# A graph network on one core: SyncE fetches 64 of a round's 4096 rows by register-addressed row transfers

### What does this kernel compute?

```python
def _gcn_layer(x, W, b, src, dst, n_nodes):
    h = x @ W
    norm = dinv[src] * dinv[dst]            # dinv = rsqrt(degree + 2)
    agg = segment_sum(h[src] * norm[:, None], dst)
    return agg + h * (2.0 * dinv * dinv)[:, None] + b

g = relu(_gcn_layer(x, W1, b1)); g = relu(_gcn_layer(g, W2, b2))
x = _layernorm(x + g)
x_l = x @ W_l.T + b_l
out = segment_sum(x_l[src], dst) / max(deg, 1)[:, None] + x @ W_r.T
x = _layernorm(x + out)
```

### What does the change do?

The last gather of each round takes 64 rows. The other 64 rows of that chunk are fetched by SyncE, with one plain transfer each, whose source row number is in a register. The registers are loaded 16 at a time from a small tile that SyncE reloads once a round. SyncE begins a round when TensorE has left all eight slots of the round before, and spreads the transfers over the first seven slots, between the refills of `src_slot`. TensorE waits for all of them before the last slot.

```diff
+TAIL = 64
+TAIL_REGS = 16
...
+        tail_rows = sb("tail_rows", [1, TAIL], i32)
...
+            sp.dma_start(tail_rows[:, :], src_tail[0:1, :]).then_inc(tail_loaded, 16)
...
+            tail_row = [sp.alloc_register(f"sp_tail_row{q}") for q in range(TAIL_REGS)]
             for layer in range(3):
+                sp.wait_ge(table_stored[layer], 16 * (len(pieces) if layer == 0 else TILES + RES))
...
                         n = sp.snap(base + r * BODIES + i + 1)
+                        last = SLOTS - 1
+                        sp.wait_ge(tail_loaded, n * 16)
+                        stand_alone(sp)
+                        sp.wait_ge(split_free, n * SLOTS)
+                        stand_alone(sp)
                         for s in range(SLOTS):
+                            for q in range(TAIL * s // last, min(TAIL * (s + 1) // last, TAIL)):
+                                if q % TAIL_REGS == 0:
+                                    sp.load(tail_row, tail_rows[0:1, q:q + TAIL_REGS])
+                                row = sp.snap(tail_row[q % TAIL_REGS], min_val=0, max_val=n_nodes - 1)
+                                at_row = P - TAIL + q
+                                sp.dma_start(rows[at_row:at_row + 1, last, (CHUNKS - 1) * D:CHUNKS * D],
+                                             table[layer][bass.ds(row, 1), :]).then_inc(tail_fetched[layer], 16)
 
                             sp.wait_ge(gathered[s], n * (16 * CHUNKS))
                             sp.dma_start(src_slot[:, s, :], src[:, bass.ds(i * BODY + BODY + s * CHUNKS, CHUNKS)])\
                               .then_inc(src_loaded[s], 16)
+                        sp.dma_start(tail_rows[:, :], src_tail[bass.ds(i + 1, 1), :]).then_inc(tail_loaded, 16)
...
                             for c in range(CHUNKS):
+                                own = P - TAIL if s == SLOTS - 1 and c == CHUNKS - 1 else P
                                 pool.indirect_dma_start(
-                                    rows[:, s, c * D:(c + 1) * D], None, table[layer],
-                                    bass.IndirectOffsetOnAxis(ap=src_slot[:, s, c:c + 1], axis=0))\
+                                    rows[0:own, s, c * D:(c + 1) * D], None, table[layer],
+                                    bass.IndirectOffsetOnAxis(ap=src_slot[0:own, s, c:c + 1], axis=0))\
                                     .then_inc(gathered[s], 16)
...
                             pe.wait_ge(onehot_made, n + (s + 1))
+                            if s == SLOTS - 1:
+                                pe.wait_ge(tail_fetched[layer], (r * BODIES + i + 1) * (16 * TAIL))
```

More of the change, by code:

```diff
@@ L26, with gnn_program @@
 SELF_LOOP_W = 2.0
-def gnn_program(nc, n_nodes, x, src, dst, dst_groups, w1, b1, w2, b2, wl, bl, wr, out):
+def gnn_program(nc, n_nodes, x, src, src_tail, dst, dst_groups, w1, b1, w2, b2, wl, bl, wr, out):
     fp32 = mybir.dt.float32
@@ L187, in gnn_program @@
         gathered = [sem(f"gathered{s}") for s in range(SLOTS)]
+        tail_loaded = sem("tail_loaded")
+        tail_fetched = [sem(f"tail_fetched{n}") for n in range(3)]
         hi_made = sem("hi_made")
@@ L325, in _ @@
                               .then_inc(src_loaded[s], 16)
+                        sp.dma_start(tail_rows[:, :], src_tail[bass.ds(i + 1, 1), :]).then_inc(tail_loaded, 16)
+            sp.wait_ge(tail_loaded, sp.snap(passes * (3 * BODIES * 16) + 16))
             for s in range(SLOTS):
@@ L999 @@
         "src_cols": np.concatenate([src_cols, src_cols[:, :BODY]], axis=1),
+        "src_tail": np.concatenate([src_cols[P - TAIL:, BODY - 1::BODY], src_cols[P - TAIL:, BODY - 1:BODY]], axis=1).T,
         "dst_cols": dst_all.reshape(-1, P).T,
```

### Where does the old version spend its time?

One profiled execution on the slowest core, in us unless ns is written; L12 is line 12 of the kernel. 1 busy time (PEld: TensorE's weight loads), 2 busy tenths in 40 slices (PEclk: granted clock), 3 DMA queues, 4 the chain that ended last, 5 costly groups with the idle time before them and its releaser, 6 DMA issues.

```text
span 3398.6 us, 70103 instructions
## 1 busy us (share of the span) xinstructions
PE 3148.9 (93%) x9820; PEld 1694.5 (50%) x9821; DVE 1785.3 (53%) x5065; ACT 1657.9 (49%) x2513; POOL 2376.9 (70%) x2508
## 2 busy tenths in 40 slices
PE   8399999999999979999999989978999999999999
PEld 8244444444444435454445445534555555555554
DVE  8644444444444435555555555544555555555554
ACT  0144555555545434555545555534555555555554
POOL 0277777777777757777777777747777777777772
PEclk9999999999999989999999999989999999999999
DMA  4777777777777767888887888857777777777773
GB/s 162 278 226 234 235 235 235 235 235 236 235 234 236 226 189 238 245 256 249 249 248 243 248 248 249 250 187 222 230 236 235 231 238 231 232 229 232 227 222 110
DMA packets 357061, 783.24 MB, mean 230 GB/s; under 512 B 137457, under 2 KB 137586, under 8 KB 356296
## 3 DMA queue, kind: packets, MB, share of 16 engines
q0 software_dynamic: 199680, 654.47, 63.8%
q10 hardware_dynamic: 55824, 102.78, 8.6%
q1 hardware_dynamic: 100792, 19.61, 3.0%
HBM read 725.26 MB, written 51.38 MB: 229 GB/s over the span
## 4 chain that ended last, share of the span: by engine, by line
PE 49%; POOL 28%; issue 14%; DMA 4%; ACT 2%; ACTq 1%; DVE 1%; POOLq 1%; DVEq 0%; PEldq 0%
POOL rows L361 28%; PE agg_ps L916 20%; PE prod_ps L861 8%; PE agg_ps L913 6%; PE agg_ps L914 5%; PE prod_ps L865 5%; DMA rows<-table,src_slot 3%; PE turn_ps L833 2%; PE turn_ps L877 1%; ACT part_hi L509 1%; PE agg_ps L885 1%; PE turn_ps L875 1%; DMA table<-rows 1%; PE agg_ps L895 0%; ACT hi_ps L506 0%
## 5 line engine op out<-in xcount | busy, mean ns | idle before, releaser
L361 POOL DMA_INDIRECT rows<-table,src_slot x2496 | 2369.8, 949 | 964.3 <-issue 926.2
L506 ACT ACTIVATE hi_ps<-rows 128x512 fp32r<-128x512 f32 x1248 | 707.3, 593 | 1266.8 <-DMA rows<-table,src_slot 837.8
L916 PE MATMUL agg_ps<-rows,whole_hot 128*128 128x512 f32 x2496 | 1201.0, 604 | 0.0
L767 DVE TENSOR_TENSOR part_lo<-rows,hi_ps 128x512 fp32r<-128x512 f32 x1248 | 800.9, 681 | 640.0 <-ACT hi_ps L506 638.5
L913 PE MATMUL agg_ps<-part_hi,onehot 128*128 128x512 f32 x1248 | 661.0, 530 | 173.9 <-ACT part_hi L509 156.0
L916 PEld LDWEIGHTS agg_ps<-rows,whole_hot 128*128 128x128 f32 x2496 | 482.5, 193 | 368.6 <-issue 312.1
L509 ACT ACTIVATE part_hi<-rows 128x1024 fp32r<-128x1024 f32 x624 | 649.5, 1041 | 0.0
L761 DVE TENSOR_SCALAR onehot<-window,dst_rel 128x128 fp32r<-128x128 bf16 x1248 | 318.6, 307 | 602.6 <-issue 492.5
L914 PE MATMUL agg_ps<-part_lo,onehot 128*128 128x512 f32 x1248 | 499.9, 401 | 0.0
L913 PEld LDWEIGHTS agg_ps<-part_hi,onehot 128*128 128x128 f32 x1248 | 239.1, 192 | 407.1 <-issue 378.5
L761 DVE TENSOR_SCALAR whole_hot<-window,dst_rel 128x128 f32<-128x128 bf16 x1248 | 316.3, 304 | 0.0
(11 more groups left out here) (112 smaller groups left out, 1835.6 us busy)
## 6 DMA issues: line engine op xcount, KB each, us to landing
rows<-table,src_slot POOLq DMA_INDIRECT x2496, 3.8
mine<-table ACTq DMA_DIRECT2D x147, 256.0 KB, 4.4
table<-z ACTq DMA_DIRECT2D x98, 256.0 KB, 4.2
pair<-x_rows ACTq DMA_DIRECT2D x49, 256.0 KB
y_rows<-z ACTq DMA_DIRECT2D x49, 256.0 KB
src_slot<-src_cols SPq DMA_DIRECT2D x632, 2.0 KB, 3.2
rows<-x_rows SPq DMA_DIRECT2D x3, 2048.0 KB, 19.9
table<-rows ACTq DMA_DIRECT2D x3, 2048.0 KB, 15.6
```

The costliest lines, as they stand in the source:

```text
L361: pool.indirect_dma_start(rows[:, s, c * D:(c + 1) * D], None, table[layer], bass.IndirectOffsetOnAxis(ap=src_slot[:, s, c:c + 1], axis=0))\
L506: act.activation(hi_ps[:, (s * PAIRED + c) % HI_BANKS, :], rows[:, s, c * D:(c + 1) * D], ACT.Copy).then_inc(hi_ps_made, 1)
L767: dve.tensor_tensor(part_lo[:, s % SPLIT, c * D:(c + 1) * D], rows[:, s, c * D:(c + 1) * D], hi_ps[:, (s * PAIRED + c) % HI_BANKS, :], ALU ...
L916: last = pe.matmul(to, hot, rows[:, s, c * D:(c + 1) * D], start=False, stop=False)
```

### How long did it take before?

| | us |
|---|---|
| median of three runs (3402.98 to 3407.68) | 3404.96 |
| the profiled execution, its own time | 3400.64 |
| its span | 3398.6 |
| TensorE busy | 3148.9 (93%) |
| GpSimd busy, 2496 gathers | 2376.9 (70%) |
| VectorE busy | 1785.3 (53%) |
| ScalarE busy | 1657.9 (49%) |

### What happened to the run time?

The edit cost 8.4% of the run time.

The kernel with the change takes 3690.58 us (median of 4 runs, 3686.18 to 3693.72), against 3405.54 us for the kernel before on the same chip: a ratio of 1.0836, 95% interval 1.0818 to 1.0855. It is 285 us slower, or 3.7 us for each of its 78 rounds on average.

A forecast was written before the change was run, and what follows sets the result against it. Gathers were taken to pace layers 0 and 1, TensorE layer 2. With SyncE's loop fitting at 37 us against 40.0, the shorter gather's 18 to 23 us, less a little for disturbed DMA, gave 3405 - 17 = 3388 us, range 3372 to 3560.

The forecast's parts named there:

- What bounds the kernel: Rounds of 32 gathers, one every 1.25 us, pace layers 0 and 1 at 40.0 us a round; TensorE paces layer 2.
- The gain: Halving one gather per round saves 0.35 to 0.45 us, 18 to 23 us over 52 rounds; nothing in layer 2.
- The loop: SyncE waits for TensorE to leave slot 7, TensorE for all rows: 37 us against 40.0, so it just fits.
- Rows: SyncE's row transfers with register work take 0.40 us each, 26 us per round of 64.
- Six refills and four register loads together: SyncE's refills and register loads within the loop take 4 us per round.
- The landing: In the loop, the landing of the rows takes 3.2 us.
- TensorE on the last slot: TensorE's work on slot 7, within the loop, takes about 4 us.
- the likeliest case: The loop fits, leaving the gather's saving less a little: 3388 us; faster by over 0.2% had chance 0.56.
- The case on the other side: SyncE rows at 0.50 us make the loop 43.5 us, about 3630 us; slower by over 0.2% had chance 0.34.
- Disturbance by the extra transfers: Disturbed DMA takes a little off the gather's saving, leaving 17 us off 3405.

### Why was the prediction wrong?

The main cause of the 285 us is a serial loop that is longer than a round of gathers. SyncE starts a round only when TensorE has left the last slot, TensorE enters the next last slot only when all 64 rows have landed, and one turn takes 44.8, 45.2 and 44.0 us in layers 0, 1 and 2 (44.6 in the mean) against 40.2, 40.1 and 40.7 us for the rounds of gathers before. With all transfers and loads kept, but the rows landing in a tile that nobody waits for, the kernel took 3401.8 us beside 3400.9 us for the kernel before. The step of the prediction that failed is the length of this loop, put at 37 us, and in it above all the register loads, which were given next to nothing and take 5.15 us a round.

- **What bounds the kernel: right.** It was said that gathers 1.25 us apart pace layers 0 and 1, and TensorE layer 2. With the loop cut, with 32 rows in place of 64, and with the loads taken out of the rounds, the time came back to that bound or to within 9 us of it: 3401.8, 3399.5 and 3410.2 us.
- **The gain, 18 to 23 us from a shorter gather: wrong, by a factor of ten.** The step was that the 0.95 us go mostly with the rows. A gather of 64 rows takes 0.907 us against 0.946 for 128, so 0.04 us a round, 2 us over layers 0 and 1. The short gather alone, with nothing put in place of the other rows, gave 3399.9 us against 3400.9, no difference that can be measured. The Trainium skill, "DMA: Bandwidth & Descriptors", section "Anatomy of one DMA — SWDGE (gpsimd) path", says that many descriptors can be emitted before their incremental cost shows; the trace agrees, with 0.04 us for 64 rows.
- **The loop: its mechanism was right, its size wrong.** It was put at 37 us, just under 40.0, and called the danger. Its terms were:
  - Rows: 0.40 us each, 26 us; measured 0.419, 26.8 us. Right.
  - Six refills and four register loads together: 4 us. The refills put about 0.58 us each into the round, 3.5 us, which left 0.5 us for the loads; they take 5.15 us (1.29 us each). This is the largest miss, 4.6 us. With the loads taken out of the rounds the kernel took 3410.2 us in place of 3690.6. With two loads of 32 registers for four of 16, 0.65 us less in a round, it took 3629.9 us, with the right rows fetched.
  - The landing: 3.2 us. It takes 2.65 us in the mean from the end of the last row's issue. Near enough.
  - TensorE on the last slot: about 4 us; 5.9 us in the mean from the landing to the end of the slot. After an idle stretch of 8.28 us its granted clock was 0.50, and the slot took 5.50 us. At 45 of 75 last landings the clock was at that lower level. The clock was not in the estimate.
- **No room was left for a miss.** 37 against 40.0 us was called a fit and made the likeliest case, though the loads had no row of their own behind them. Once the loop is longer than a round of gathers, an error counts in every round, while the gain was capped at 23 us.
- **The case on the other side: the right event for another reason.** A row at 0.50 us was to give a loop of 43.5 us and about 3630 us. The rows stayed at 0.419 us; the loads, and TensorE's slot at the lower clock, made it 44.6 us. The range ended at 3560 us, below that very case.
- **The layer changes: left out.** Even the slow case priced only the rounds. A loop that is longer than the gathers' round falls behind them, and the next layer waits for it: TensorE's last sum of layers 0 and 1 came 36 us after the last gather in place of 9, and the two layer changes hold 52 us of the loss. In layer 2, which TensorE paces, the loss was smallest, 46 us against 130 and 118, as that case had said.
- **Disturbance by the extra transfers: none.** A little was taken off for it, and the kernel with all of them and the loop cut is at a ratio of 1.0002.

### What carries over to other kernels?

When work is moved to an idle engine, look for a wait at each end of it: two waits that close a loop over one buffer turn the idle engine's work into a serial term, and each turn has to be well below the pace of the pipeline, with every term taken from a row of its own kind. Ask first what the removed work costs per row and what it costs per instruction; halving the rows of an instruction whose time is fixed gains nothing, whatever the other side costs. Such a wait can also cost TensorE its clock and so lengthen the loop itself: here a last slot of 5.50 us at the lower level after 8.28 us of idling. And a loop that is only a little too long still pays at the end of every layer for what it has fallen behind: one of 42.5 us a turn (TensorE waiting only ahead of the last chunk) paid 49 us there, one of 44.6 us paid 52.

### What did the runs show that had not been expected?

- **A register load costs by register.** On SyncE the one load of a single register took 0.465 us in the kernel before, loads of 16 registers 1.235 us and loads of 32 registers 2.128 us (medians): about 0.055 us for each register from 16 to 32. The Trainium skill, "DMA: Bandwidth & Descriptors", section "Latency and other measured facts", gives about 600 ns as the floor of such a load; the load of one register was below that, and the measurement decides.
- **A gather's time hardly goes with its rows.** 0.907 us for 64 rows and 0.946 us for 128, in two kernels each, and 0.915 us for the 96 rows of the kernel with 32 rows on SyncE (medians).
- **Small transfers from SyncE are nearly free in themselves.** 4992 row transfers beside gathers that keep the DMA engines about 80% busy moved the time by a ratio of 1.0002 (0.9993 to 1.0012), when nobody waits for them.
- **A loop has a threshold.** With 32 rows the kernel took 3399.5 us and with 64 rows 3690.6 us; between nothing and 285 us lie half of the transfers and two register loads a round.
